# Row updates added by VectorE, four table-row buffers, and dense blocks dealt out 18, 3 and 28 in a graph kernel

### Which function is being tuned?

```python
h = relu(concat([x[col], edge_attr_16], 1) @ W1 + b1)              # layer 0
x = layernorm(x + segment_sum(h @ W2 + b2, row))
hp = einsum('nf,hfo->hno', x, w)                                    # layer 1: attention of 4 heads
att = segment_softmax(leaky_relu(a_src[:, src] + a_dst[:, dst] + fc_b))
x = layernorm(x + segment_sum(att * hp[:, dst], src).mean(heads) + bias)
x = layernorm(x + segment_sum(x[src] * edge_weight, dst) @ weight)  # layer 2
msg = relu(x[src] + edge_attr_32)                                   # layer 3 (GINE)
x = layernorm(x + relu(mlp((1 + eps) * x + segment_sum(msg, dst))))
# layernorm(x) = (x - mean) / sqrt(var + eps), over the 32 features
```

### Which lines change?

The x-by-dst block D is centered in a step of its own ("center") behind the first three source blocks. In layer 0 the updates are then only turned by TensorE, and VectorE adds them to D, as layer 1 did already; the inverse deviation is written to PSUM in both layers. In the two last source blocks of layer 0 VectorE adds the sum to the turned rows, and one centering product takes the place of two. Table rows use four buffers. The dense parts hold 18, 3 and 28 blocks in place of 15, 6 and 28; the second no longer waits for its stores at its end; and the third part's steps beside the wide rows are dealt out unevenly, none behind the last.

```diff
-DENSE = ((0, 15), (15, 21), (21, ND))
+DENSE = ((0, 18), (18, 21), (21, ND))
-FILL_FINAL, FILL_ROWS = 5, 10
+FILL_FINAL = 5
+FILL_ROWS = (10, 10, 10, 10, 20, 10, 0)
...
+        def row_buf(b):
+            return (RI, AB)[b // 2 % 2][b % 2]
...
-            def store(l, n, ap):
-                sp.wait_ge(act_n[l], n.act + 1)
-                sp.dma_start(ap, RI[l]).then_inc(st_n[l], 16)
+            def store(L, b):
+                sp.wait_ge(act_n[b % 2], before["table", L, b].act + 1)
+                sp.dma_start(rows128(table, b), row_buf(b)).then_inc(row_out[b % 4], 16)
...
-            def act_rows_out(l, n, free=None):
-                wait_pe(l, n.pe + 1)
-                if n.store:
-                    act.wait_ge(st_n[l], 16 * n.store)
-                copy(l, RI[l][:, :], ps[l][1][:, 0:W])
+            def act_rows_out(L, b):
+                wait_pe(b % 2, before["table", L, b].pe + 1)
+                if b >= 4:
+                    act.wait_ge(row_out[b % 4], 16 * rows_stored(L, b))
+                copy(b % 2, row_buf(b), ps[b % 2][1][:, 0:W])
...
                 for l in range(DL):                      # dense_end on ScalarE, and alike on VectorE
-                    act.wait_ge(dst_[l], 16 * dense_blocks(l, e))
+                    if L == 0:
+                        act.wait_ge(dst_[l], 16 * dense_blocks(l, e))
...
-                dense_some(2, 2 * FILL_ROWS)             # rows_in, on each engine
+                dense_some(2, 2 * FILL_ROWS[b])
...
+            for b in range(NB):                          # ScalarE, before["center", b]
+                act_rows_in(b % 2, before["center", b], blk(D, b))
...
-                act_ln(b % 2, before["other", 0, b], zero_c)
+                act_sum_ln(0, b)
...
-                one(nc.scalar.activation(HB[l][:, :], HB[l][:, :], ACT.Exp, scale=-0.5), l)
+                one(nc.scalar.activation(ps[l][1][:, 0:W], HB[l][:, :], ACT.Exp, scale=-0.5), l)
...
+            for b in range(NB):                          # TensorE, ahead of begin(1, before["back", 0])
+                begin(b % 2, before["center", b])
+                mm(ps[b % 2][0], center[:, :], blk(D, b)).then_inc(pe_n[b % 2], 1)
...
-            for b in range(NB):
-                pe_ln_rows(b % 2, before["other", 0, b], blk(D, b))
+            rows_normed(0)
...
-            local(0, (MID,), T2, cen, 1)
+            pe_ln(1, before["local", 0, MID], blk(S, MID))
...
+            def rows_normed(L):                          # TensorE; layer 1 had the same loop
+                for b in (0, 1):
+                    rows_turned(L, b)
+                for b in range(NB):
+                    l, n = b % 2, before["other", L, b]
+                    pe.wait_ge(act_n[l], n.act + 1)
+                    mm(ps[l][1], mean[:, :], HB[l][:, :]).then_inc(pe_n[l], 1)
+                    if b + 2 < NB:
+                        rows_turned(L, b + 2)
...
+            def rows_added(L, b, shift):                 # VectorE
+                l, n = b % 2, before["other", L, b]
+                dve.wait_ge(pe_n[l], n.pe + 1)
+                one(v.scalar_tensor_tensor(out=blk(D, b), in0=ps[l][0][:, 0:W], scalar=shift, in1=blk(D, b),
+                                           op0=ALU.add, op1=ALU.add), l)
+            def rows_out(L, b):
+                l, n = b % 2, before["other", L, b]
+                dve.wait_ge(act_n[l], n.act + 3)
+                dve.wait_ge(dve_n[l], n.dve + 1)
+                one(v.tensor_tensor(blk(D, b), blk(D, b), ps[l][1][:, 0:W], ALU.mult), l)
+            def rows_summed(b):                          # b = MID, MID + 1, in place of ScalarE's copy
+                dve.wait_ge(pe_n[1], before["turn", 0, b].pe + 1)
+                one(v.tensor_tensor(blk(S, b), ps[1][0][:, 0:W], blk(T2, b), ALU.add), 1)
```

More of the change, by code:

```diff
@@ L76 @@
 STEPS = {
-    "turn_in": (1, 1, 0, 0, 0), "ln_rows": (2, 3, 1, 1, 0), "rows_out": (1, 1, 0, 0, 1), "ln": (2, 3, 1, 0, 0),
+    "turn_in": (1, 1, 0, 0, 0), "ln_rows": (2, 3, 1, 1, 0), "turn_sum": (1, 0, 1, 0, 0), "rows_out": (1, 1, 0, 0, 1), "ln": (2, 3, 1, 0, 0),
     "mlp": (2, 1, 1, 0, 0), "edge": (5, 5, 0, 0, 0), "score": (1, 1, 0, 0, 0), "score_src": (1, 0, 0, 0, 0), "attend": (8, 1, 4, 0, 0),
-    "spread": (1, 2, 0, 0, 0), "ln_sum": (2, 3, 2, 1, 0), "to_row4": (2, 1, 1, 0, 0), "from_row4": (2, 2, 2, 0, 0), "final": (1, 3, 2, 0, 0),
+    "spread": (1, 2, 0, 0, 0), "ln_sum": (2, 3, 2, 1, 0), "center": (1, 1, 0, 0, 0), "to_row4": (2, 1, 1, 0, 0), "from_row4": (2, 2, 2, 0, 0), "final": (1, 3, 2, 0, 0),
 }
 D_PE, D_ACT, D_DVE, D_STEPS = 4, 12, 9, 10
-DENSE = ((0, 15), (15, 21), (21, ND))
+DENSE = ((0, 18), (18, 21), (21, ND))
 def dense_order(a, e):
@@ L150, in count_steps @@
                 step(b % 2, "turn_in", "turn", 0, b)
+            for b in range(NB):
+                step(b % 2, "center", "center", b)
         before["back", L] = Count(*now[1])
@@ L159, in count_steps @@
             for b in range(NB):
-                step(b % 2, "ln_rows", "other", 0, b)
+                step(b % 2, "ln_sum", "other", 0, b)
             for b in range(EARLY, MID):
@@ L165, in count_steps @@
             for b in range(MID, NB):
-                step(1, "turn_in", "turn", 0, b)
+                step(1, "turn_sum", "turn", 0, b)
                 step(1, "ln", "local", 0, b)
@@ L335, in build @@
         ld_n = [sem("load_lane0"), sem("load_lane1")]
-        st_n = [sem("store_lane0"), sem("store_lane1")]
+        row_out = [sem(f"row_out{i}") for i in range(4)]
         dpe, dact, ddve, dld, dst_ = ([sem(f"dense_{n}{l}") for l in range(DL)] for n in ("pe", "act", "dve", "load", "store"))
@@ L382, in lane_of, with rows_stored @@
             return lanes[i >= DENSE[1][0]][i % DL]
+        def row_buf(b):
+            return (RI, AB)[b // 2 % 2][b % 2]
+        def rows_stored(L, b):
+            return L * len(range(b % 4, NB, 4)) + b // 4
         def uses(b):
@@ L499, in lane_done @@
                     sp.wait_ge(act_n[l], n.act)
-                if n.store:
-                    sp.wait_ge(st_n[l], 16 * n.store)
-            def store(l, n, ap):
-                sp.wait_ge(act_n[l], n.act + 1)
-                sp.dma_start(ap, RI[l]).then_inc(st_n[l], 16)
+            def store(L, b):
+                sp.wait_ge(act_n[b % 2], before["table", L, b].act + 1)
+                sp.dma_start(rows128(table, b), row_buf(b)).then_inc(row_out[b % 4], 16)
             def updates_in(L):
@@ L528, in _ @@
                 for b in range(NB):
-                    store(b % 2, before["table", L, b], rows128(table, b))
-                for b in range(2):
-                    sp.wait_ge(st_n[b], 16 * (before["table", L, NB - 2 + (NB - b) % 2].store + 1))
+                    store(L, b)
+                for i in range(4):
+                    sp.wait_ge(row_out[i], 16 * rows_stored(L + 1, i))
                 sp.sem_inc(table_out, 1)
@@ L724, in act_relu, with act_sum_ln @@
                 one(nc.scalar.activation(o, ps[l][u][:, 0:W], ACT.Relu, bias=bias), l)
+            def act_sum_ln(L, b):
+                l, n = b % 2, before["other", L, b]
+                act.wait_ge(dve_n[l], n.dve + 1)
+                one(nc.scalar.activation(HB[l][:, :], blk(D, b), ACT.Square), l)
+                wait_pe(l, n.pe + 2)
+                one(nc.scalar.activation(HB[l][:, :], ps[l][1][:, 0:W], ACT.Ln, bias=eps_c), l)
+                act.wait_ge(act_n[l], n.act + 2)
+                one(nc.scalar.activation(ps[l][1][:, 0:W], HB[l][:, :], ACT.Exp, scale=-0.5), l)
             act.preload_act_table_set("natural_log_exp_and_others")
@@ L919, in rows_in @@
                     one(nc.scalar.activation(blk(o, b), ps[1][v][:, 0:W], f), 1)
-                dense_some(2, 2 * FILL_ROWS)
+                dense_some(2, 2 * FILL_ROWS[b])
             for b in range(NB):
-                act_rows_out(b % 2, before["table", 0, b])
+                act_rows_out(0, b)
             for b in range(EARLY):
                 act_rows_in(b % 2, before["turn", 0, b], blk(S, b))
+            for b in range(NB):
+                act_rows_in(b % 2, before["center", b], blk(D, b))
             for b in range(EARLY):
@@ L937, in _ @@
             for b in range(MID, NB):
-                act_rows_in(1, before["turn", 0, b], blk(S, b))
                 act_ln(1, before["local", 0, b], zero_c)
@@ L954, in _ @@
             for b in range(NB):
-                act_rows_out(b % 2, before["table", 1, b])
+                act_rows_out(1, b)
                 if b == 1:
@@ L964, in weight_rows @@
                 wait_pe(l, n.pe)
+                act.wait_ge(row_out[2 + l], 16 * rows_stored(2, 2 + l))
                 copy(l, AB[l][:, :].rearrange("p (m f) -> p m f", f=F),
                      weight[:, b * KB * C:(b + 1) * KB * C].rearrange("p (m o) -> p m o", o=1).to_broadcast([P, KB * C, F]))
[L968 to L975, removed]
-                one(nc.scalar.activation(HB[l][:, :], HB[l][:, :], ACT.Exp, scale=-0.5), l)
```

(53 more changed lines are left out.)

### Where does the old version spend its time?

How to read it: one execution, slowest core, us unless ns; L and a number is a source line. 1 busy time by engine, 2 the same in 40 slices (tenths; PEclk the granted TensorE clock), 3 DMA queues, 4 the chain that set the end, 5 groups by cost and what they waited for, 6 DMA issues and landing times.

```text
span 2213.7 us, 13101 instructions
## 1 busy us (share of the span) xinstructions
PE 932.4 (42%) x3629; PEld 553.4 (25%) x3629; DVE 1176.7 (53%) x2359; ACT 519.2 (23%) x905; POOL 1485.2 (67%) x1462
## 2 busy tenths in 40 slices
PE   0101012612833667768566476877632665000000
PEld 0000001211331445334233334544421333000000
DVE  8777877978285761367536834777637312000000
ACT  0100000200312664201355233656521222000000
POOL 7777777777777777300672177777764777777777
PEclk9999999855966999989868687999856788555555
DMA  3843122221121222001113108333310000000000
GB/s 105 306 98 111 51 42 43 48 49 23 34 74 36 91 65 60 6 22 44 38 31 101 60 12 201 102 95 105 96 55 23 11 12 11 11 11 11 11 11 10
DMA packets 130629, 128.93 MB, mean 58 GB/s; under 512 B 80268, under 2 KB 100368, under 8 KB 130296
## 3 DMA queue, kind: packets, MB, share of 16 engines
q1 hardware_dynamic: 45026, 61.60, 8.6%
q0 software_dynamic: 46208, 37.50, 8.0%
q10 hardware_dynamic: 39312, 28.91, 4.4%
HBM read 62.65 MB, written 66.05 MB: 58 GB/s over the span
## 4 chain that ended last, share of the span: by engine, by line
POOL 31%; DVE 28%; PE 20%; issue 13%; ACT 6%; DMA 1%; DVEq 0%; POOLq 0%; ACTq 0%; SPq 0%
POOL out L593 18%; PE ps L1012 10%; DVE rest L1574 8%; DVE rest L1575 6%; POOL big L583 5%; POOL work L583 4%; DVE big L1740 3%; PE ps L1124 2%; POOL work L588 2%; POOL row L593 2%; ACT big L751 1%; DVE rest L1569 1%; DVE rest L1596 1%; PE ps L1083 1%; PE ps L1078 1%
## 5 line engine op out<-in xcount | busy, mean ns | idle before, releaser
L588 POOL DMA_INDIRECT work<-table,from x132 | 149.3, 1131 | 273.5 <-SPq L532 234.1
L593 POOL DMA_INDIRECT out<-big,src_end x196 | 202.9, 1035 | 93.5 <-issue 62.1
L583 POOL DMA_INDIRECT big<-in_x,src_id x196 | 204.1, 1041 | 59.8 <-issue 59.8
L593 POOL DMA_INDIRECT out<-big,dst_end x196 | 193.0, 985 | 66.2 <-issue 64.8
L583 POOL DMA_INDIRECT big<-attN,edge_id x196 | 194.0, 990 | 61.5 <-issue 61.5
L583 POOL DMA_INDIRECT big<-in_x,big x200 | 193.1, 965 | 61.7 <-issue 61.7
L1124 PE MATMUL ps<-ident,rest 128*128 128x128 f32 x160 | 50.3, 441 | 386.6 <-DVEq L1567 386.6
L1574 DVE TENSOR_TENSOR rest<-rest 128x128 f32<-128x128 f32 (+1 forms) x510 | 171.1, 336 | 17.6
L1575 DVE TENSOR_TENSOR rest<-rest 128x128 f32<-128x128 f32 (+1 forms) x510 | 165.3, 324 | 0.0
L583 POOL DMA_INDIRECT big<-row,src_row x112 | 115.9, 1035 | 40.3 <-issue 40.3
L1836 DVE SCALAR_TENSOR_TENSOR big<-ps,cols,work 128x896 f32<-128x896 f32 x35 | 40.3, 1150 | 171.9 <-ACT work L720 171.9
(11 more groups left out here) (365 smaller groups left out, 2596.8 us busy)
## 6 DMA issues: line engine op xcount, KB each, us to landing
row<-work SPq DMA_DIRECT2D x7, 1792.0 KB
table<-work SPq DMA_DIRECT2D x21, 448.0 KB, 2.5
rest<-in_x ACTq DMA_DIRECT2D x34, 256.0 KB, 3.3
out<-rest ACTq DMA_DIRECT2D x34, 256.0 KB, 2.2
attN<-big SPq DMA_DIRECT2D x8, 988.8 KB
work<-upd SPq DMA_DIRECT2D x14, 448.0 KB, 3.5
row<-big SPq DMA_DIRECT2D x7, 896.0 KB, 8.0
big<-in_x ACTq DMA_DIRECT2D x15, 256.0 KB, 2.8
```

The costliest lines, as they stand in the source:

```text
L583: nc.gpsimd.indirect_dma_start(out=o, out_offset=None, in_=t, in_offset=bass.IndirectOffsetOnAxis(ap=index[:, m:m + 1], axis=0)).then_inc( ...
L588: nc.gpsimd.indirect_dma_start(out=o, out_offset=None, in_=t, in_offset=bass.IndirectOffsetOnAxis(ap=index[:, m:m + 1], axis=0), bounds_ch ...
L593: nc.gpsimd.indirect_dma_start(out=t, out_offset=bass.IndirectOffsetOnAxis(ap=index[:, m:m + 1], axis=0), in_=i, in_offset=None, bounds_ch ...
```

### How fast was the old version?

| stretch of the span, us | what runs | PE busy | DVE busy | ACT busy | POOL busy | PEclk |
|---|---|---|---|---|---|---|
| 655 to 704 | backward sums, first source rows | 18.86 | 31.59 | 8.89 | 39.53 | 0.68 |
| 704 to 829 | first dense part (15 blocks) | 75.32 | 90.22 | 74.78 | 97.18 | 0.92 |
| 829 to 876 | x-by-dst rows, layer 0 | 36.54 | 8.04 | 21.55 | 35.51 | 0.96 |
| 1121 to 1193 | weights' rows, second dense part (6 blocks) | 45.71 | 34.73 | 39.09 | 47.05 | 0.76 |
| 1193 to 1243 | x-by-dst rows, layer 1 | 26.39 | 39.20 | 19.68 | 0.00 | 0.70 |
| 1243 to 1263 | table rows, layer 2 | 14.21 | 19.69 | 6.42 | 0.39 | 0.76 |
| 1655 to 1685 | last wide rows and dense steps | 17.15 | 15.88 | 11.41 | 0.02 | 0.84 |
| 1932 to 2195 | output scatters | 0.00 | 0.00 | 0.00 | 195.93 | 0.50 |

### Faster or slower?

The kernel needs nearly the same time, 0.26% less.

The changed kernel took 2208.8 us (median of 20; 2205.49 to 2219.7) beside 2214.3 us before (median of 20). The ratio is 0.9974, with a 95% interval of 0.9965 to 0.9982: 5.5 us faster, where 35 us were forecast. The profiled execution spans 2207.4 us.

The account below looks back on a forecast made before the run. In each of five changed stages the prediction asked which engine ends it last; the terms -29 + 21 - 8 - 3 - 11 - 5 summed to -35 us on 2215, so 2180 us, range 2162 to 2200.

Parts of the forecast that it names:

- the wait for the dense stores before the output scatters: GpSimd's 31.5 us wait before the first output scatter: dense steps moved ahead leave some 2.5 us, -29 us.
- layer 0's x-by-dst rows: Rows behind the first dense part, 5.94 us a block: centering moves into TensorE's waiting, about 4.7 us left, -8 us.
- The second part's term, -11: Second dense part: three blocks for six, store no longer waited for; layer 1's updates' loads at 1183.80, rows at 1194.
- Three more blocks in the first part: First dense part: a TensorE, ScalarE and VectorE chain brings one block every 7.04 us; three more add 21 us.
- One centering product less in the two late source blocks: Two late source blocks: each loses a centering product, -3 us.
- Four buffers for table rows: Layer 2's table rows: a 2.45 us store holds each of the last blocks; four buffers save about 5 us.
- The forecast's way of ending slower: Dense steps run behind the gathers, scatters start no sooner, only some 8 us come back: 2228 us; chance of slower 0.03.

### Why the gain was a sixth of the forecast

The small gain is the difference of two large terms. Moving the last dense steps ahead of the last wide rows made the kernel before 18 us faster by itself (2216.8 to 2198.6 us). Moving three dense blocks from the second dense part into the first made it 15 us slower by itself (2216.8 to 2231.7 us, ratio 1.0056). That move is the main cause of so small a gain: with the dense parts put back to 15, 6 and 28 blocks the changed kernel took 2195.2 us in place of 2208.8. All other parts of the change together brought some 3 us by the medians (2198.6 to 2195.2), too little for these runs to resolve.

The move is not the main error of the forecast, though. It was forecast to cost 10 us (21 more in the first part, 11 returned by the second), and it cost 14 to 18: 4 to 8 of the 29.5 us by which the forecast missed. The other gains were forecast at 45 us (29, 8, 3 and 5), and the kernel without the move gained 21.6 (2216.8 to 2195.2 us). So the forecast failed in the sizes of its gains, each of which came out too large. The largest miss is the wait for the dense stores before the output scatters: 2.5 of 31.5 us were to be left, as the stores were to land while GpSimd still gathers, and 11.7 were left. The next is layer 0's x-by-dst rows: 8 us were forecast, and none can be measured in the time.

The second part's term, -11, took the issue of a load for the start of the work that needs it. I read that the loads of layer 1's updates were issued at 1183.80 us and the rows that need them started at 1194, and took the gap as what a shorter dense part could win. But from that issue to the first square of the rows it is another 6.4 us (load, turn and add). So GpSimd's path, through its update list and these loads, led the second dense part's path by only 4.6 us (1190.2 against 1194.85). Shortening the dense part's path wins those 4.6 us and no more, while three blocks ahead of both paths cost the full 21: the list takes 123 to 126 us whatever the dense parts hold, and it starts only once layer 1's table rows are out. After the change its loads were issued at 1205.30, 21.5 us later. In all, a delay of 25.4 us ahead of layer 1 was still 16.9 at these rows: 4.6 us are this lead, 1.5 a list that started sooner against that delay, and 2.4 a list that ran shorter, within the spread of 123 to 126.

The steps, one by one:

- The wait before the output scatters. Moving the last dense steps ahead of the last wide rows was forecast at -29 us; the wait fell from 31.5 to 11.7, which is -20. That the wait would shrink, and that this would reach the end, was right: by itself this dealing brought 18 us. The size was off because ScalarE's program still has the last three stores behind its copies of the last wide rows. The last block was finished at 1656.7 us, its store was issued at 1674.6. With the stores issued ahead of those copies the wait was 0.7 us, and the kernel took 2203.0 us. "PSUM — Partial Sum Buffer" of the Trainium skill says (Engine vs sequencer instructions) that ScalarE's queue is a strict first-in, first-out; the trace agrees, with an issue 10 ns behind the copy's start.
- Three more blocks in the first part: +21 us. From the load of the first rows to the end of the last block 15 blocks took 123.8 us, and 18 blocks 144.7 to 144.8 in three kernels. So the term was right for these. The profiled execution of the changed kernel took 149.4, and that of the move alone 149.2; in both, one more block ran with products of 2.09 us in place of 1.14.
- Layer 0's x-by-dst rows: forecast -8, measured -2.2 in the stretch from the last dense block's end (47.2 to 45.0 us), and nothing in the time (2209.6 us with the old rows put back, against 2208.8). Two things in the trace stand against the gain. The wait for the dense stores (2.8 us) used to hide behind TensorE's first centering product and lies open now, as VectorE has to wait for it before its first add. And TensorE, with less to do, was granted 0.79 of its clock in place of 0.96; seven mean products took 19.0 us, where seven of 1.78 would take 12.5. With four tiles of a block turned twice, five of the seven came back to 1.78 us and the stretch took 41.9 us, but the kernel took 2208.6 us, so what the stretch is worth at the end stays open.
- One centering product less in the two late source blocks: forecast -3, measured -0.2 (81.9 to 81.7 us from layer 0's next blocks to layer 1's sums). On the chain the products around the last source block did fall from 4.34 to 3.03 us, but the score products right behind them took 4.45 us in place of 2.92, at a granted clock of 0.89 in place of 1.00 in the 15 us around both.
- Four buffers for table rows: forecast -5, measured -1.4 in layer 2 (19.2 to 17.8 us). TensorE hands over a block every 1.56 us; with two buffers the waits stretched two blocks from 3.1 to 3.5 us, as the stores of the two buffers overlapped already. A store of 2.45 us on the chain was not 2.45 us of gain.
- The forecast's way of ending slower was dense steps that run behind the gathers. They did not: the dense blocks ended at 1656.7 us, 13 us before the last wide rows had landed (1670.1).

### What carries over to other kernels?

When work moves from one stage to an earlier one, ask of each wait in the later stage whether what ends it moves too: a time read from the old trace is fixed only if nothing on its path is shifted. Compare paths from their common start to the same end, the first instruction that needs both, as a load's issue is not yet its data in use. Take from a shortened path no more than the other path's lead, and charge in full what is put ahead of both. When a wait for stores is to be emptied by doing the work earlier, look at where the issuing engine's own program places the stores.

### What did the runs show of the hardware?

Relieving TensorE slowed it. In layer 0's rows it lost a centering product a block, its granted clock fell from 0.96 to 0.79 of 2.4 GHz, and the mean product took 2.8 to 3.4 us in five of seven blocks and 1.78 in two. It was no accident of one execution: in four profiled kernels with the old rows, the changed one with these put back among them, the clock there was 0.96 to 0.99, in three with the new rows 0.67 to 0.83. Turning four tiles of a block twice, work that changes no result, brought the clock to 0.91 and the product back to 1.78 us in five blocks. "TensorE: Matmul & The Clock Gate" of the Trainium skill (What's actually happening) names two levels, 1.2 and 2.4 GHz; the products here agree, with 3.37 us beside 1.78, and those between them may have run partly at each.

GpSimd's scatters ran at their own pace: from the first scatter to the end it took 528.7 us before and 527.8 after, and so the earlier first scatter was worth its full shift. It was not so everywhere: with the last stores issued ahead of the copies of the last wide rows it took 530.9 us, and single scatters took up to 2.4 us, against a median of 0.98. What slowed these was not taken apart.
